# A graph network's edge loop: the shared row is loaded back from memory instead of added by a second matmul

### What does this kernel compute?

```python
f  = linear(x) * attr                       # per node, 160 wide: 64 scalars, 32 vectors of 3
h  = act(edge_scalars @ Wfc1 ...)           # layer 0: two hidden steps (gelu); layer 1: one (silu)
w  = h @ Wfc_last                           # 192 weights for each edge
g  = f[src]                                 # gather
mid = products of w, g and the edge's y     # 96 scalars, 96 vectors
z  = segment_sum(mid, dst) @ Wl2            # sums over edges with the same destination
x  = layernorm(x + own(x) + scale * z)
```

### What was edited?

The last of a group's 128 slot rows (partition 127 of `zrow`) no longer comes from the projection; it is loaded from the stored sums, one row of 161 floats at the group's first node, once the store of the group before has landed. `place` sends that slot to row 0, so one matmul does both sums. `zrow` gets two buffers; `carry` and its preparation go; the slot numbers get one more multiplication by a mask. On SyncE the store comes ahead of the group's loads and the new load behind them. The span check at the start allows one slot fewer.

```diff
@@ -59,7 +59,7 @@
 EPS = 1e-5
 PREP = 6
 DOTS = 3
-SPAN_STEPS = 15
+SPAN_STEPS = 16
 PAIR = 2
 BLOCKS = NT // PAIR
 READY = UNROLL + 2
@@ -274,11 +274,12 @@
         prod = sb("prod", [P, 2, 2, PN])
         sel = sb("sel", [P, 2, TILES, NB, SLOTS])
         rel = sb("rel", [P, TILES])
+        slot_first = sb("slot_first", [P, 1])
         slot_col = sb("slot_col", [P, 1])
         place = sb("place", [P, UNROLL, P])
-        carry = sb("carry", [P, UNROLL, P])
+        mask = sb("mask", [P, 1])
         zA1, zA2, zB = (sb(n, [P, P]) for n in ("zA1", "zA2", "zB"))
-        zrow = sb("zrow", [P, ZW])
+        zrow = sb("zrow", [P, 2, ZW])
         zsum = sb("zsum", [P, UNROLL, ZW])
 
         earlier = sb("earlier", [P, P])
@@ -343,7 +344,7 @@
         for l in range(2):
             e = {n: sem(f"e{l}_{n}") for n in (
                 "l1", "h1", "l2", "h2", "w", "prods", "scattered", "evac_b", "evac", "prep", "dots",
-                "projected", "z", "combined", "zsum", "stored", "tick", "done",
+                "projected", "z", "combined", "zsum", "stored", "carried", "tick", "done",
                 "turn", "g_gathered", "added", "acc_zeroed")}
             for n in ("loaded", "ea_in", "gathered"):
                 e[n] = [sem(f"e{l}_{n}{b}") for b in range(UNROLL)]
@@ -398,10 +399,14 @@
                 row = sp.value_load(bases[0:1, g.at()], min_val=0, max_val=N_NODES)
                 sp.wait_ge(e["zsum"], g.times(1, 1))
                 sp.sem_inc(e["tick"], 1)
-                if g.has(-1):
-                    sp.wait_ge(e["stored"], g.times(16, 0))
-                    sp.sem_inc(e["tick"], 1)
                 sp.dma_start(acc_dram[L.n][bass.ds(row, P), :], zsum[:, g.b, :]).then_inc(e["stored"], 16)
+
+            def load_carry(g):
+
+                row = sp.value_load(bases[0:1, g.at()], min_val=0, max_val=N_NODES)
+                sp.wait_ge(e["stored"], g.times(16, 0))
+                sp.sem_inc(e["tick"], 1)
+                sp.dma_start(zrow[P - 1:P, g.b % 2, :], acc_dram[L.n][bass.ds(row, 1), :]).then_inc(e["carried"], 16)
 
             def body(g):
                 b = g.b
@@ -409,15 +414,19 @@
 
                     sp.wait_ge(e["prods"], g.times(PAIRS, -PAIRS * (UNROLL - 1)))
                     sp.sem_inc(e["tick"], 1)
+                if g.j is not None or g.c >= STORE_LAG:
+                    store(g.plus(-STORE_LAG))
                 load_group(sp, L, g.at(), b, e["loaded"][b], e["ea_in"][b])
+                if g.j is None and g.c == 0:
+                    sp.dma_start(zrow[P - 1:P, 0, :], zeros[P - 1:P, 0:ZW]).then_inc(e["carried"], 16)
+                if g.j is not None or g.c >= STORE_LAG:
+                    load_carry(g.plus(1 - STORE_LAG))
                 if L.deep and g.j is None and g.c == UNROLL:
                     load_attr_b(sp)
                     sp.wait_ge(n0["base"], CHUNKS)
                 if L.deep and g.j is None and UNROLL <= g.c < UNROLL + CHUNKS // 2:
                     store_base(sp, 2 * (g.c - UNROLL))
                     store_base(sp, 2 * (g.c - UNROLL) + 1)
-                if g.j is not None or g.c >= STORE_LAG:
-                    store(g.plus(-STORE_LAG))
                 blk = block_at(g, LATE, 3)
                 if blk:
                     load_block(sp, L.n, blk)
@@ -428,6 +437,8 @@
                     body(G(j, c))
             for c in range(GROUPS - STORE_LAG, GROUPS):
                 store(G(None, c))
+                if c + 1 < GROUPS:
+                    load_carry(G(None, c + 1))
             sp.wait_ge(e["stored"], 16 * GROUPS)
             for blk in TAIL:
                 load_block(sp, L.n, blk)
@@ -654,7 +665,7 @@
                 act.wait_ge(e["projected"], g.times(1, 1))
                 if g.has(-1):
                     act.wait_ge(e["combined"], g.times(1, 0))
-                nc.scalar.activation(zrow[:, :], z_ps[:, 0:ZW], ACT.Copy).then_inc(e["z"], 1)
+                nc.scalar.activation(zrow[0:P - 1, g.b % 2, :], z_ps[0:P - 1, 0:ZW], ACT.Copy).then_inc(e["z"], 1)
 
             def zsums(g):
 
@@ -729,7 +740,7 @@
                     evacuate_b(broad)
                     evacuate_a(broad, aggA_ps[0]).then_inc(e["turn"], 1)
                     turn(f"z{t}")
-                    nc.scalar.activation(zrow[:, :], z_ps[:, 0:ZW], ACT.Copy).then_inc(e["turn"], 1)
+                    nc.scalar.activation(zrow[:, 0, :], z_ps[:, 0:ZW], ACT.Copy).then_inc(e["turn"], 1)
                     turn(f"zsum{t}")
                     nc.scalar.activation(zsum[:, 0, :], z_ps[:, 0:ZW], ACT.Copy).then_inc(e["turn"], 1)
 
@@ -864,10 +875,8 @@
             def combine(g):
 
                 pe.wait_ge(e["z"], g.times(1, 1))
-                last = mm(z_ps[:, 0:ZW], place[:, g.b, :], zrow[:, :], True, not g.has(-1))
-                if g.has(-1):
-                    last = mm(z_ps[:, 0:ZW], carry[:, g.b, :], zsum[:, (g.b - 1) % UNROLL, :], False, True)
-                last.then_inc(e["combined"], 1)
+                pe.wait_ge(e["carried"], g.times(16, 16))
+                mm(z_ps[:, 0:ZW], place[:, g.b, :], zrow[:, g.b % 2, :]).then_inc(e["combined"], 1)
 
             def body(g):
                 for q in range(PAIRS):
@@ -942,7 +951,7 @@
                         turn(f"project{t}")
                         project(L).then_inc(e["turn"], 1)
                         turn(f"combine{t}")
-                        mm(z_ps[:, 0:ZW], place[:, 0, :], zrow[:, :]).then_inc(e["turn"], 1)
+                        mm(z_ps[:, 0:ZW], place[:, 0, :], zrow[:, 0, :]).then_inc(e["turn"], 1)
 
             def one(blk):
                 block_turn(pe, blk)
@@ -1102,23 +1111,21 @@
                     if g.has(-UNROLL):
 
                         dve.wait_ge(e["combined"], g.times(1, -(UNROLL - 1)))
-                    window, window_before = (
-                        (bases[:, (g.c + k):(g.c + k) + 1] if g.j is None else bases[:, bass.ds(g.j * UNROLL + (g.c + k), 1)])
-                        for k in (0, -1 if g.has(-1) else 0))
+                    window = bases[:, g.c:g.c + 1] if g.j is None else bases[:, bass.ds(g.j * UNROLL + g.c, 1)]
                     step(nc.vector.tensor_tensor(rel[:, :], ints[:, b, TILES:2 * TILES],
                                                  ints[:, b, 2 * TILES:3 * TILES], ALU.subtract))
-                    step(nc.vector.scalar_tensor_tensor(out=slot_col[:, :], in0=ints[:, b, 3 * TILES:NI],
+                    step(nc.vector.scalar_tensor_tensor(out=slot_first[:, :], in0=ints[:, b, 3 * TILES:NI],
                                                         scalar=c_(C_PMOD, 1), in1=window, op0=ALU.add, op1=ALU.subtract))
-                    step(nc.vector.scalar_tensor_tensor(out=carry[:, b, 0:1], in0=window, scalar=c_(C_PART, 1),
-                                                        in1=window_before, op0=ALU.subtract, op1=ALU.is_equal))
                     own(1)
                     step(nc.vector.tensor_tensor(
                         sel[:, d, :, NB - 1, :], rel[:, :].unsqueeze(2).to_broadcast([P, TILES, SLOTS]),
                         c_(C_SLOT, SLOTS).unsqueeze(1).to_broadcast([P, TILES, SLOTS]), ALU.is_equal))
                     own(2)
+                    step(nc.vector.tensor_tensor(slot_col[:, :], slot_first[:, :], mask[:, :], ALU.mult))
+                    own(4)
                     step(nc.vector.tensor_scalar(place[:, b, :], c_(C_SLOT, P), slot_col[:, 0:1], None, ALU.is_equal))
                 else:
-                    own(4)
+                    own(3)
                     step(nc.vector.tensor_tensor(
                         sel[:, d, :, 0:NB - 1, :],
                         sel[:, d, :, NB - 1, :].unsqueeze(2).to_broadcast([P, TILES, NB - 1, SLOTS]),
@@ -1277,7 +1284,6 @@
             nc.vector.memset(ones[:, :], 1.0)
             nc.vector.memset(tT2[:, :, :], 0.0)
             scaled_quads(dve, 2)
-            nc.vector.memset(carry[:, :, :], 0.0)
             nc.vector.memset(ea[:, :, :], 0.0).then_inc(s["memsets"], 1)
             scaled_quads(dve, 3)
 
@@ -1299,6 +1305,7 @@
             dve.wait_ge(s["dst_in"], 32)
             dve.wait_ge(s["bases_in"], 16)
             dve.wait_ge(s["consts_in"], 16)
+            link(nc.vector.tensor_scalar(mask[:, :], c_(C_PART, 1), P - 1.5, None, ALU.is_lt))
 
             link(nc.vector.tensor_tensor(span, dst_all, first_all, ALU.subtract))
             scaled_quads(dve, 4)
@@ -1326,7 +1333,7 @@
                 in1=ready, op0=ALU.mult, op1=ALU.subtract))
             link(extreme(12, span[:, 0:last_block], ALU.max))
             nc.vector.tensor_scalar(worst[:, 13:14], worst[:, 12:13], 0.5 - PAIR * P, None, ALU.is_gt)
-            for a, lim, op in ((0, SLOTS - 0.5, ALU.is_gt), (1, -0.5, ALU.is_lt), (2, 0.5, ALU.is_gt),
+            for a, lim, op in ((0, SLOTS - 1.5, ALU.is_gt), (1, -0.5, ALU.is_lt), (2, 0.5, ALU.is_gt),
                                (3, -0.5, ALU.is_lt)):
```

### What does the profiler show before the change?

One profiled execution on the slowest core, in us unless ns is written; L12 is line 12 of the kernel. 1 busy time (PEld: TensorE's weight loads), 2 busy tenths in 40 slices (PEclk: granted clock), 3 DMA queues, 4 the chain that ended last, 5 costly groups with the idle time before them and its releaser, 6 DMA issues.

```text
span 4183.2 us, 87271 instructions
## 1 busy us (share of the span) xinstructions
PE 3987.2 (95%) x21614; PEld 2969.8 (71%) x21614; DVE 2751.3 (66%) x9433; ACT 1659.9 (40%) x4501; POOL 3077.3 (74%) x3154
## 2 busy tenths in 40 slices
PE   6999999999999999999979999999999998999997
PEld 4677777777777777777757777777777776777765
DVE  3566776767676776767646666666666666666665
ACT  4244444444444444444423333333333333333333
POOL 3777777777777777777747777777777777777774
PEclk9899999999999999999979899899899899898898
DMA  8533333333333333333323333333333333333333
GB/s 269 155 89 93 89 91 90 91 93 88 94 89 91 90 91 92 88 93 90 91 61 87 87 91 91 88 91 87 92 88 90 88 92 92 87 92 88 91 90 68
DMA packets 388405, 396.94 MB, mean 95 GB/s; under 512 B 187200, under 2 KB 320960, under 8 KB 388352
## 3 DMA queue, kind: packets, MB, share of 16 engines
q0 software_dynamic: 150528, 257.10, 24.5%
q1 hardware_dynamic: 220976, 112.64, 10.7%
q10 hardware_dynamic: 16848, 26.60, 1.8%
HBM read 331.60 MB, written 64.43 MB: 95 GB/s over the span
## 4 chain that ended last, share of the span: by engine, by line
PE 48%; POOL 31%; issue 14%; DMA 4%; DVE 2%; ACT 1%; POOLq 0%; SPq 0%; ACTq 0%; DVEq 0%
PE bank L781 47%; POOL gath L492 31%; DMA gath<-f,ints 2%; DMA ysb<-in_y 1%; DVE prod L1004 0%; DMA xT<-in_xT 0%; ACT two L756 0%; DVE prod L1007 0%; DVE stats L1042 0%; PE bank L803 0%; DVE prod L1001 0%; PE bank L804 0%; SPq L366 0%; POOLq L130 0%; DVE dots L993 0%
## 5 line engine op out<-in xcount | busy, mean ns | idle before, releaser
L492 POOL DMA_INDIRECT gath<-f,ints x3136 | 3041.3, 970 | 1004.7 <-issue 968.5
L781 PEld LDWEIGHTS bank<-sel,prod 128*128 128x128 f32 x12544 | 1716.4, 200 | 648.2 <-DVE prod L1007 202.8
L781 PE MATMUL bank<-sel,prod 128*128 128x64 f32 x12544 | 1662.9, 278 | 132.4 <-DVE prod L1007 112.8
L781 PE MATMUL bank<-weights,h 128*128 128x384 f32 x3136 | 1421.3, 537 | 0.0
L1001 DVE TENSOR_TENSOR prod<-bank,gath 128x256 f32<-128x256 f32 x1568 | 663.7, 423 | 817.7 <-PE bank L781 783.7
L781 PEld LDWEIGHTS bank<-weights,h 128*128 128x128 f32 x3136 | 521.9, 199 | 362.4 <-issue 244.1
L988 DVE TENSOR_TENSOR gy<-gath,ysb 128x768 f32<-128x768 f32 x392 | 376.4, 960 | 419.5 <-DMA gath<-f,ints 418.9
L664 ACT ACTIVATE zsum<-bank 128x161 f32<-128x161 f32 x392 | 119.6, 305 | 1123.8 <-PE bank L781 1118.8
L1004 DVE TENSOR_TENSOR prod<-bank,gath 128x192 f32<-128x192 f32 x1568 | 545.0, 348 | 0.0
L576 ACT ACTIVATE h<-bank 128x512 f32<-128x512 f32 x588 | 351.1, 597 | 432.3 <-PE bank L781 423.7
L781 PE MATMUL bank<-ea,weights 32*128 32x512 f32 x784 | 452.8, 658 | 8.0 <-DMA ea<-in_ea 4.6
(11 more groups left out here) (76 smaller groups left out, 2505.7 us busy)
## 6 DMA issues: line engine op xcount, KB each, us to landing
gath<-f,ints POOLq DMA_INDIRECT x3136
acc<-zsum SPq DMA_DIRECT2D x392, 80.5 KB
rows_in<-acc SPq DMA_DIRECT2D x98, 161.0 KB, 2.6
ea<-in_ea SPq DMA_DIRECT2D x196, 64.0 KB
xn<-in_x SPq DMA_DIRECT2D x14, 560.0 KB, 4.8
f<-two ACTq DMA_DIRECT2D x14, 560.0 KB, 5.2
base<-base SPq DMA_DIRECT2D x14, 560.0 KB
xT<-base SPq DMA_DIRECT2D x49, 160.0 KB, 2.9
```

The source lines that it names most:

```text
L492: nc.gpsimd.indirect_dma_start(g_out, None, f_dram[l][:, :], bass.IndirectOffsetOnAxis(ap=idx, axis=0)).then_inc(done, 16)
L781: return nc.tensor.matmul(out, lhsT, rhs, start=start, stop=stop)
```

### How long did it take before?

| what | value |
|---|---|
| median of 3 runs | 4187.66 us (4181.45 to 4190.38) |
| profiled execution, its own time | 4185.06 us |
| its span | 4183.2 us |
| PE (TensorE) busy | 3987.2 us, 95% |
| POOL (GpSimd) busy | 3077.3 us, 74% |
| DVE (VectorE) busy | 2751.3 us, 66% |
| ACT (ScalarE) busy | 1659.9 us, 40% |
| chain that ended last | PE 48%, POOL 31%, issue 14%, DMA 4% |
| mean granted TensorE clock | 0.943 |

### Faster or slower?

The edit cost 0.59% of the run time.

The kernel with the change took 4213.42 us (median of 4 runs, 4210.91 to 4216.41) against 4187.32 us for the kernel before: 1.0059 times as long, 95% interval [1.0047, 1.0071]. It is slower by 26 us between the two medians. (The ratios in this document are estimates over all runs; they differ by up to 0.0005 from the ratio of the two medians beside them.) That is a small change, but one clear of the noise. The mean granted TensorE clock of the profiled execution is 0.926 (0.943 before).

A forecast was written before the change was run, and what follows sets the result against it. The prediction took GpSimd's gather issue to bound the edge loop, counted nothing for the dropped matmul or VectorE's trade, and added about 1 us per layer: 4,187.7 + 2, about 4,189 us, 8 times in 10 between 4,173 and 4,212.

The forecast's parts named there:

- GpSimd's gather issue bounds the edge loop: Edge loop, both layers: GpSimd's issue of 3,136 gathers, not the matmuls, sets the pace, 4,046 of the 4,183.2 us span.
- a TensorE that paces the first layer: First layer's groups: 196 x 0.44 us come off, giving 4,101 us; a faster kernel was given 0.12.
- Some 170 us of TensorE's time, off the path, so I count nothing for it: Placing on TensorE: a 0.44 us matmul dropped in each of 391 groups saves no kernel time.
- VectorE trades one small operation for another, also off the path: VectorE's preparation in each group: one small operation replaces another, with no time counted for it.
- The trip through memory, hidden with 1.8 us to spare: Store, row load, next placing: row there 8.4 us after the placing, next placing at 10.18 us, so TensorE doesn't wait.
- a loop of 10.8 us that paces the groups: Memory loop, if transfers took 3.8 us: paces all 392 groups, 0.6 us each, about 4,420 us; slower was given 0.23.
- About 1 us for each layer where it drains: End of each layer: nothing hides the trip through memory there, so about 1 us is added per layer.
- The sum, 4,189 us in 4,173 to 4,212: Whole kernel: about 4,189 us, no change, 8 times in 10 within the range; same was given 0.65.

### Why was the prediction wrong?

The main cause of the loss is the dropped matmul itself. It shortened TensorE's work in a group, VectorE's operations began earlier against GpSimd's gathers, and more gathers were held up by them. Dropping that matmul alone, in the kernel before, made it slower by 0.34% (4197.8 against 4181.76 us). The changed kernel, timed a second time, took 1.0053 times as long as before; with its placing matmul issued twice, which restores TensorE's length and nothing else, it took 1.0013 times as long. By these ratios some 17 of 22 us came back.

- **"GpSimd's gather issue bounds the edge loop": right.** Gathers stay back to back in both kernels: no idle time between two of them is above 0.32 us except the one between the layers. The rival, a TensorE that paces the first layer and would give 4,101 us, is ruled out by the slower kernel with the matmul dropped alone.
- **"Some 170 us of TensorE's time, off the path, so I count nothing for it": this step failed.** (The trace has 390 such matmuls and not 391.) It took the length of a gather as given. In these traces a gather lasts 0.95 us unless a VectorE operation on two SBUF operands (above all `sel`, or `gy` and `dots`, products of the gathered rows with the edge's y) began before it and is still running 0.13 us after its start; then it waits until that operation ends. TensorE releases VectorE's operations: in the first layer VectorE's products waited 353 us for TensorE before and 214 us after. So an engine that was off the path set how often gathers are held. In the median, in one of every four groups (of 1,024 edges and eight gathers) of the first layer, `sel` (the 0.68 us product that fills the slot matrix) used to end 0.08 us into the eighth gather, which does no harm; with the change it ends 0.54 us into the seventh, which adds 0.4 us. Where the step counted nothing, the matmul dropped alone lengthened the gathers by 15 us in sum; in the two profiles of the changed kernel they were held 13 and 18 us longer than before.
- **"VectorE trades one small operation for another, also off the path": half right.** With this trade alone, in the kernel before, it cost 0.17% (interval 0.03 to 0.30%), 7 us that the profiled execution doesn't show; how it costs them stays open.
- **The trip through memory, hidden with 1.8 us to spare: right in that TensorE doesn't wait.** Its issues came near the forecast: in the group read, the row was asked for 5.45 us after the placing (forecast 5.8), with the next placing 3.44 us away. When the row landed isn't seen, so the 1.8 us aren't shown. With the store moved ahead, the row loaded into a spare tile and TensorE waiting for it, and both matmuls kept, the kernel took 4181.5 us against 4181.76. So the strongest way to a slower kernel that the prediction named, a loop of 10.8 us that paces the groups, did not come about.
- **"About 1 us for each layer where it drains": not settled.** From the last gather of the first layer to the first of the second the trace shows 47.3 us before, and in two profiles of the changed kernel 50.5 and 47.1. That varies more between executions than the term is large.
- **The sum, 4,189 us in 4,173 to 4,212: missed.** The median was 4213.42 in the first timing, 4205.94 in the second, which lies inside the range although the same step had failed. In the first profile the usual gather was 949 ns long instead of 946, which is 9 us and enough to decide between outside and inside; all later profiles, the changed kernel's among them, have 946.

The second profile of the changed kernel has a span 14.6 us longer than before's, less than the 17.8 us by which its gathers are longer. It is the fastest of seven executions, and the median lost 22.6 us; what the other executions lose beyond it was not seen.

### What carries over to other kernels?

Where GpSimd's indirect gathers set the pace, their duration is no constant: look at the longest of them and at which VectorE operation had begun just before they did. Shortening an engine off the path can then lengthen the path, because it moves the operations that collide; a run that drops the work alone and one that puts a dummy of the same length back tell this apart from every other part of a change. Estimate such effects before any saving of a fraction of a microsecond in a group is called free. Where the collisions will fall after a change is hard to foresee: cutting `sel` into two halves was meant to give back 10 to 20 us and gave back none that can be told from noise.

### What did the runs show of the hardware?

- A gather was held by a VectorE operation on two SBUF operands that had begun before it. In the traces before and after, all 560 of the `sel`, `gy` and `dots` operations that had begun more than 0.05 us before a gather and still ran 0.13 us into it made it longer, up to 1,724 ns against the usual 946. Of 683 that began after the gather, one did. Products that read PSUM did not hold gathers: with such a product on the gathered rows running 0.13 us into a gather, one of 960 gathers was longer before and none of 828 after.
- It goes the other way as well, for one operation. `place`, which compares a row of constants with the slot numbers, usually takes 0.28 to 0.29 us. In the kernel after, the 27 of them that began 0.5 to 0.6 us into a gather took 0.40 to 0.50 us and ended 0.05 us after the gather; the 118 that began in a gather's first 0.4 us kept their usual time. Its mean went from 298 ns before to 325 after. The Trainium skill, "SBUF — State Buffer", section "Who interferes with whom", says that the order of issue decides which of the two engines is blocked. The held gathers and the 27 late `place` operations agree with that; the 118 early ones, issued after the gather too, were not blocked.
- The usual gather was 949 ns in one execution and 946 in all others, at unchanged durations of ScalarE's and VectorE's operations (`h` 597 and 597 ns, `sel` 682 and 682). No run tells why.
